# A graph network's relation layer: 832 row gathers written out instead of looped, and a table built from two node blocks at a time

### What is the reference?

```python
def relation_layer_ref(feat, weight, src, dst, etypes):    # feat [3125, 64], weight [16, 64, 64]
    h = feat[src]
    def step(m, rw):
        r, w_r = rw
        mask = jnp.where(etypes == r, 1.0, 0.0).astype(h.dtype)
        return m + mask[:, None] * (h @ w_r), None
    m, _ = jax.lax.scan(step, jnp.zeros((e, d_out)), (jnp.arange(16), weight))
    return jax.ops.segment_sum(m, dst, num_segments=3125)
...
x = _layernorm(x + relation_layer_ref(x, L2_gnn_weight, src, dst, edge_type_16))
```

### What does the change do?

Four things change in the relation layer. The loop of GpSimd over rounds of gathers is written out, so that each gather takes its indices straight from the stored list at a fixed address; the copy of 16 indices per round into a small staging tile goes away with it. The numbers 0 to 127 with which VectorE compares are first copied into PSUM bank 5. Blocks are turned in pairs (two blocks of 64 features fill 128 partitions), the weights are loaded twice, for partitions 0 to 63 and 64 to 127, and the products of the two blocks of a pair are issued one after the other on the two halves of TensorE's rows. The copying of the products out of PSUM is split between ScalarE (the first 512 columns) and VectorE (the second), with five buffers in place of three.

```diff
@@ -1054,68 +1054,75 @@
                 layernorm(core, chain, core.x[:, :, :], u)
 
 
-def gather_rows(core, pool, table, index, staged, rows, used, staged_ready, started, gathered):
+def gather_rows(core, pool, table, index, rows, used, gathered):
     nc = core.nc
-
-    def round_of_groups(r, half):
-        for slot in range(RING):
-            q = r * RING + slot
-            if not (isinstance(r, int) and r == 0):
-                pool.wait_ge(used, (q - (RING - 1)) * GROUP)
-            if slot == 0:
-                nc.gpsimd.tensor_copy(staged[:, half, :], index[:, bass.ds(q * GROUP, RING * GROUP)])                  .then_inc(staged_ready, 1)
-                pool.wait_ge(staged_ready, r + 1)
-            pool.sem_inc(started, 1)
-            for u in range(GROUP):
-                at = slot * GROUP + u
-                nc.gpsimd.indirect_dma_start(
-                    out=rows[:, slot, u, :], out_offset=None, in_=table,
-                    in_offset=bass.IndirectOffsetOnAxis(ap=staged[:, half, at:at + 1], axis=0))                  .then_inc(gathered[slot], 16)
-
-    round_of_groups(0, 0)
-    round_of_groups(1, 1)
-    with pool.Fori(1, ROUNDS // 2) as two:
-        for half in range(2):
-            round_of_groups(two * 2 + half, half)
+    for q in range(ITEMS // GROUP):
+        slot = q % RING
+        if q >= RING:
+            pool.wait_ge(used, (q - (RING - 1)) * GROUP)
+        for u in range(GROUP):
+            i = q * GROUP + u
+            nc.gpsimd.indirect_dma_start(
+                out=rows[:, slot, u, :], out_offset=None, in_=table,
+                in_offset=bass.IndirectOffsetOnAxis(ap=index[:, i:i + 1], axis=0)).then_inc(gathered[slot], 16)
 
 
 def relation_layer(core, edges, prefetch_on_sync):
+
     nc, ins = core.nc, core.ins
     with ExitStack() as stage:
         sem = lambda n: core.sem(n, stage)
         edges.load_lists(core, stage)
         lists_loaded = sem("r_lists")
-        rows, hots, staged, zeros = core.carve(
-            COUNTS_FREE, ([P, RING, GROUP, D], F32), ([P, RING, GROUP, P], F32), ([P, 2, RING * GROUP], I32),
-            ([P, BANK], F32))
-        MADE = 3
-        weights, x_t = core.sb("r_weights", [P, RELATIONS, D], F32, stage), core.sb("r_x_t", [P, PADDED], F32, stage)
+        rows, hots, zeros = core.carve(
+            COUNTS_FREE, ([P, RING, GROUP, D], F32), ([P, RING, GROUP, P], F32), ([P, BANK], F32))
+        MADE, PAIRS = 5, -(-BLOCKS // 2)
+        weights, x_t = core.sb("r_weights", [P, RELATIONS, D], F32, stage), core.sb("r_x_t", [P, PAIRS, P], F32, stage)
         made = core.sb("r_made", [P, MADE, RELATIONS * D], F32, stage)
+        work = x_t[:, :, :].rearrange("p i e -> p (i e)")[:, 0:BLOCKS * D].rearrange("p (b f) -> p b f", f=D)
         table = nc.dram_tensor("relation_table", [PADDED * RELATIONS, D], F32).ap()
         table_rows = table.rearrange("(n r) f -> n (r f)", r=RELATIONS)
-        loaded = sem("r_loaded")
-        multiplied, evacuated = sem("r_multiplied"), sem("r_evacuated")
+        loaded, turned, turned_kept = sem("r_loaded"), sem("r_turned"), sem("r_turned_kept")
+        multiplied, evacuated = sem("r_multiplied"), [sem("r_evacuated0"), sem("r_evacuated1")]
         written = [sem(f"r_written{n}") for n in range(MADE)]
         used, gathered = sem("r_used"), [sem(f"r_gathered{n}") for n in range(RING)]
-        started = sem("r_started")
-        staged_ready, hots_ready, zeros_ready = sem("r_staged"), sem("r_hots"), sem("r_zeros")
+        hots_ready, zeros_ready = sem("r_hots"), sem("r_zeros")
         summed = sem("r_summed")
-        on_tensor, on_scalar, all_copied = transposed_nodes(core, core.x, D, x_t)
-        sums = core.psum[:, 0:BLOCKS * D]
+        sums, iota, iota_ready = core.psum[:, 0:BLOCKS * D], core.bank(5)[:, 0:P], sem("r_iota")
+        IN_BANK = BANK // P
+        turned_banks = -(-PAIRS // IN_BANK)
 
         def destination_hots(slot, q):
             return nc.vector.tensor_tensor(
-                hots[:, slot, :, :], core.iota[:, :].unsqueeze(1).to_broadcast([P, GROUP, P]),
+                hots[:, slot, :, :], iota.unsqueeze(1).to_broadcast([P, GROUP, P]),
                 edges.dloc[:, bass.ds(q * GROUP, GROUP)].unsqueeze(2).to_broadcast([P, GROUP, P]), ALU.is_equal)
+
+        def rows_of(pair):
+            return 2 * D if 2 * pair + 1 < BLOCKS else D
+
+        def evacuate(engine, half):
+
+            for b in range(BLOCKS):
+                engine.wait_ge(multiplied, b + 1)
+                if b >= MADE:
+                    engine.wait_ge(written[b % MADE], 16 * (b // MADE))
+                to, of = made[:, b % MADE, half * BANK:(half + 1) * BANK], core.bank(2 * (b % 4) + half)
+                if half:
+                    nc.vector.tensor_copy(to, of).then_inc(evacuated[half], 1)
+                else:
+                    nc.scalar.activation(to, of, ACT.Copy).then_inc(evacuated[half], 1)
 
         with nc.Block() as block:
             @block.sync
             def _(sp):
-                sp.dma_start(weights[0:D, :, :], ins["w_rel"].rearrange("r i o -> i r o")).then_inc(loaded, 16)
+                for n in range(2):
+                    sp.dma_start(weights[n * D:(n + 1) * D, :, :], ins["w_rel"].rearrange("r i o -> i r o"))\
+                      .then_inc(loaded, 16)
                 sp.dma_start(edges.lists[:, :, :], edges.stored_lists).then_inc(lists_loaded, 16)
                 sp.dma_start(edges.block_of[:, :], edges.stored_blocks).then_inc(lists_loaded, 16)
                 for b in range(BLOCKS):
-                    sp.wait_ge(evacuated, b + 1)
+                    for half in range(2):
+                        sp.wait_ge(evacuated[half], b + 1)
                     sp.dma_start(table_rows[b * P:(b + 1) * P, :], made[:, b % MADE, :])\
                       .then_inc(written[b % MADE], 16)
                 prefetch_on_sync(sp)
@@ -1125,12 +1132,14 @@
                 for n in range(MADE):
                     pool.wait_ge(written[n], 16 * len(range(n, BLOCKS, MADE)))
                 pool.wait_ge(lists_loaded, 32)
-                gather_rows(core, pool, table, edges.words, staged, rows, used, staged_ready, started, gathered)
+                gather_rows(core, pool, table, edges.words, rows, used, gathered)
 
             @block.vector
             def _(dve):
                 nc.vector.memset(zeros, 0.0).then_inc(zeros_ready, 1)
+                evacuate(dve, 1)
                 dve.wait_ge(lists_loaded, 32)
+                dve.wait_ge(iota_ready, 1)
                 for slot in range(RING):
                     destination_hots(slot, slot).then_inc(hots_ready, 1)
                 with dve.Fori(1, ROUNDS) as r:
@@ -1141,34 +1150,50 @@
                 dve.wait_ge(summed, 1)
                 chain(nc.vector.tensor_tensor(core.x[:, :, :], core.x[:, :, :],
                                               sums.rearrange("p (b f) -> p b f", f=D), ALU.add))
-                work = x_t[:, 0:BLOCKS * D].rearrange("p (b f) -> p b f", f=D)
                 layernorm(core, chain, core.x[:, :, :], work)
 
             @block.scalar
             def _(act):
-                on_scalar(act)
-                for b in range(BLOCKS):
-                    act.wait_ge(multiplied, b + 1)
-                    if b >= MADE:
-                        act.wait_ge(written[b % MADE], 16 * (b // MADE))
-                    nc.scalar.activation(made[:, b % MADE, :], core.bank(2 * (b % 4), 2), ACT.Copy)\
-                      .then_inc(evacuated, 1)
+                for n in range(turned_banks):
+                    act.wait_ge(turned, n + 1)
+                    lo, hi = n * IN_BANK, min((n + 1) * IN_BANK, PAIRS)
+                    full = min(hi, BLOCKS // 2)
+                    if full > lo:
+                        nc.scalar.activation(x_t[:, lo:full, :], core.psum[:, lo * P:full * P]
+                                             .rearrange("p (i e) -> p i e", e=P), ACT.Copy).then_inc(turned_kept, 1)
+                    if hi > full:
+                        nc.scalar.activation(x_t[0:D, full, :], core.psum[0:D, full * P:hi * P], ACT.Copy)\
+                          .then_inc(turned_kept, 1)
+                evacuate(act, 0)
+                act.wait_ge(evacuated[1], BLOCKS)
+                nc.scalar.activation(iota, core.iota[:, :], ACT.Copy).then_inc(iota_ready, 1)
                 layernorm_root(core, act, BLOCKS, D)
 
             @block.tensor
             def _(pe):
-                on_tensor(pe)
-                pe.wait_ge(core.banks_copied, all_copied)
-                pe.wait_ge(loaded, 16)
-                flat = weights[0:D, :, :].rearrange("p r f -> p (r f)")
-                for b in range(BLOCKS):
-                    if b >= 4:
-                        pe.wait_ge(evacuated, b - 3)
+                for pair in range(PAIRS):
+                    height = rows_of(pair)
+                    blocks = core.x[:, 2 * pair:2 * pair + height // D, :].rearrange("p b f -> p (b f)")
```

(23 more changed lines are left out.)

### Where does the old version spend its time?

One profiled execution on the slowest core, in us unless ns is written; L12 is line 12 of the kernel. 1 busy time (PEld: TensorE's weight loads), 2 busy tenths in 40 slices (PEclk: granted clock), 3 DMA queues, 4 the chain that ended last, 5 costly groups with the idle time before them and its releaser, 6 DMA issues. The chain is left out here.

```text
span 3882.9 us, 42837 instructions
## 1 busy us (share of the span) xinstructions
PE 2622.3 (68%) x11790; PEld 1343.6 (35%) x11793; DVE 2357.9 (61%) x3786; ACT 1871.9 (48%) x2480; POOL 881.8 (23%) x948
## 2 busy tenths in 40 slices
PE   5777567643333333333378999899948899999995
PEld 3333367433333333333342333333317233333331
DVE  6989574401111111111149999999973899999996
ACT  2666523310000000000028889898942888989894
POOL 0000000057777777777700000000000000000000
PEclk9989799865555555555559999999977999999997
DMA  1343300261111111111110221203030022130200
GB/s 41 103 119 102 96 1 1 79 219 24 24 24 23 24 24 24 24 24 24 24 27 5 61 60 39 82 18 103 1 109 13 5 56 65 37 84 15 77 1 18
DMA packets 158766, 184.33 MB, mean 47 GB/s; under 512 B 30658, under 2 KB 111618, under 8 KB 158596
## 3 DMA queue, kind: packets, MB, share of 16 engines
q1 hardware_dynamic: 131980, 154.98, 13.6%
q0 software_dynamic: 26624, 27.32, 4.0%
HBM read 125.58 MB, written 56.64 MB: 47 GB/s over the span
## 5 line engine op out<-in xcount | busy, mean ns | idle before, releaser
L1435 PE MATMUL psum<-counts 128*65 128x270 f32 (+1 forms) x3200 | 1229.0, 506 | 80.0 <-DVE counts L1626 61.0
L1071 POOL DMA_INDIRECT counts<-relation_table,counts x832 | 842.2, 1012 | 285.8 <-issue 244.2
L1185 PE MATMUL psum<-counts 128*128 128x64 f32 x1664 | 408.6, 427 | 734.7 <-DMA counts<-relation_table,counts 732.9
L1626 DVE SCALAR_TENSOR_TENSOR counts<-counts 128x782 f32<-128x782 f32 x800 | 774.1, 968 | 95.7 <-ACT counts L1514 95.1
L1596 DVE SCALAR_TENSOR_TENSOR counts<-counts,a_level 128x782 f32<-128x782 f32 x768 | 789.9, 1028 | 15.6 <-DMA counts<-counts_table 5.5
L1514 ACT ACTIVATE counts<-psum,a_src 128x782 f32<-128x782 f32 x800 | 721.0, 901 | 136.5 <-PE psum L1424 135.7
L1107 DVE TENSOR_TENSOR counts<-iota,item_lists 128x512 f32<-128x512 f32 x208 | 143.8, 692 | 1031.8 <-PE psum L1185 1026.9
L1507 ACT ACTIVATE psum<-counts,a_src 128x782 f32<-128x782 f32 x800 | 732.8, 916 | 24.4
L1185 PEld LDWEIGHTS psum<-counts 128*128 128x128 f32 x1664 | 370.5, 328 | 773.4 <-issue 773.4
L1435 PEld LDWEIGHTS psum<-counts 128*65 128x65 f32 x3200 | 376.5, 137 | 750.3 <-issue 561.7
L732 ACT ACTIVATE stat<-stat,eps 128x25 f32<-128x25 f32 (+1 forms) x6 | 1.9, 318 | 1254.7 <-DVE stat L722 1254.7
(11 more groups left out here) (281 smaller groups left out, 1629.9 us busy)
## 6 DMA issues: line engine op xcount, KB each, us to landing
counts<-counts_table SPq DMA_DIRECT2D x200, 391.0 KB, 3.8
counts_table<-count_staging SPq DMA_DIRECT2D x25, 1600.0 KB, 7.1
counts<-relation_table,counts POOLq DMA_INDIRECT x832, 2.5
relation_table<-r_made SPq DMA_DIRECT2D x25, 512.0 KB, 2.6
counts<-a_dst_rows SPq DMA_DIRECT2D x32, 391.0 KB, 3.6
stored_lists<-counts SPq DMA_DIRECT2D x1, 832.0 KB
item_lists<-stored_lists SPq DMA_DIRECT2D x1, 832.0 KB
x_nodes<-in_x SPq DMA_DIRECT2D x1, 800.0 KB, 4.4
```

The lines of the kernel that those rows point to most:

```text
L1071: nc.gpsimd.indirect_dma_start(out=rows[:, slot, u, :], out_offset=None, in_=table, in_offset=bass.IndirectOffsetOnAxis(ap=staged[:, half, ...
L1185: nc.tensor.matmul(core.psum[:, bass.ds(blocks[u] * D, D)], hots[:, slot, u, :], rows[:, slot, u, :], start=False, stop=True, skip_group_c ...
L1435: last = nc.tensor.matmul(sums_psum[:, lo:hi], att.values[:, j, u % HEADS, :], att.expd[:, n % WEIGHT_RING, lo:hi], start=(j == 0), stop=( ...
L1626: nc.vector.scalar_tensor_tensor(expd, expd, HUGE, att.slices[:, g % SLICE_RING, :], ALU.min, ALU.mult).then_inc(weighted, 1)
```

### What were the times without the change?

| | us |
|---|---|
| three runs | 3884.62, 3922.49, 3925.84 |
| median | 3922.49 |
| profiled execution, its own time | 3884.61 |
| its span in the profile | 3882.9 |
| granted TensorE clock, mean over the span | 0.792 of full |

### Did it help?

Run time went down by 3.1%.

The changed kernel takes 3778.11 us (median of ten runs, 3776.87 to 3783.24) against 3888.17 us for the kernel before (ten runs, the three above among them): a ratio of 0.9692 with a 95% interval of 0.9658 to 0.9725. Some runs of the kernel before, two of the first three among them, took about 40 us longer than the rest, which is why its median above was 3922 us.

A forecast was written before the change was run, and what follows sets the result against it. GpSimd's issue of gathers was taken to bound the relation layer. Savings of 45 + 36 + 11 = 92 us led from 3885 us to about 3790 us, from 3922 us to about 3830 us; 3808 us was taken, between 3768 and 3842 us.

The forecast's parts named there:

- What bounds the stretch: Relation layer: GpSimd sets the pace, waiting only for its own issue between gathers; 0.95 us a gather, 0.30 us a gap.
- 45 us for the stretched gathers: GpSimd's 832 gathers: of 52 us stretching, say 45 us return when one operand of VectorE's comparison lies in PSUM.
- 36 us for the index copies: GpSimd in the relation layer: 10.3 us of copies and 41.3 us idle behind them, less about 16 us of ordinary gaps.
- 11 us for the table: Relation table: overlapped products let writes set the end, about 8 us less; half the turns and first index copy, about 3 us.
- The other side: Loading 832 written-out gathers widens gaps to 0.50 us: 166 us more, about 3990 us; slower by over 1% had chance 0.03.
- The starting point: Time before the change: profiled 3885 us leads to about 3790 us, median 3922 us to about 3830 us; 3808 us taken.
- the forecast sum of 92 us: Whole saving in the relation layer: 45 + 36 + 11 us, up to 100 us if all stretching goes.
- the two low terms: The relation layer's 45 us for stretched gathers and 36 us for index copies.

### Why was the prediction right?

The forecast was 3808 us, between 3768 and 3842 us, faster; measured were 3778.11 us. Point by point:

- **What bounds the stretch.** It was said that GpSimd's issue of gathers sets the pace and that what is taken from it comes off the time. So it was: the stretch of gathers shrank by 99.4 us, and the whole span by 105.1 us.
- **The main cause: two things between and within GpSimd's gathers.** Of the 99.4 us, 57.1 us are shorter gathers and 42.3 us shorter gaps. A gather that met a VectorE comparison of two SBUF operands was held until the comparison ended; with one operand in PSUM that is gone. That change alone brings the kernel before 48 us (3836.32 us against 3884.70 us); undone in the changed kernel it costs 62 us (3840.49 us). With the old loop of gathers put back, together with its index copies and all that stood beside them, the changed kernel takes 3826.12 us, 48 us more; with the old table stage 3785.80 us, 8 us more. The parts are not independent: where there are index copies, 153 of the 832 gathers are longer than 1.05 us, and 197 where there are none.
- **45 us for the stretched gathers.** The forecast took 832 gathers at 0.95 us, 790 us, from the 842 us recorded and expected most of the difference back. The mechanism was right, the size low: the gathers' busy time fell by 57.1 us. Of this 49.3 us are the stretching, as the kernel before shows with nothing but the numbers moved to PSUM (792.9 us of gathers instead of 842.2 us). The other 7.8 us, which the forecast did not have, come with the indices read straight from the long list (a median of 0.944 us a gather instead of 0.952 us); why, no run shows.
- **36 us for the index copies.** The forecast took the copies and the idle time behind them, less ordinary gaps. Gaps and copies fell by 42.3 us; the forecast missed four gaps of 2.0 us. More important, the wait was put down to the copies. With the copies alone put back into written-out code the changed kernel took 3794.16 us, 16 us more; with one semaphore increment ahead of every group of gathers as well, and so between each copy and the next gather, 3827.99 us, as much as with the old loop (3826.12 us). What was removed was mainly that increment (`pool.sem_inc(started, 1)` in the diff), which the forecast did not name: with it the next gather started 0.78 us after the copy, without it 0.27 us. That the term came near its size is luck in this respect: the change took out the copies and the increment together.
- **11 us for the table.** The forecast had 8 us from the writes and 3 us from fewer turns and the first index copy. The stretch to the first gather fell by 10.8 us. The products of the two row halves overlap (26.4 us on TensorE instead of 43.2 us), and the writes to HBM set the end, as forecast: from 765.05 us on every copy out of PSUM waits for one. The DMA moved near 420 GB/s for most of the stretch, above the 383 GB/s that the forecast took.
- **The other side.** The written-out code was feared to widen the gap from 0.30 us to 0.50 us. All 831 gaps between gathers are 0.30 or 0.31 us, with no exception, although the instructions loaded in that stretch are 0.06 MB, against 0.02 MB with the loop put back. The time that the forecast named for this case is off: its 166 us on top of 3808 us make 3974 us and not 3990 us.
- **The starting point.** 3808 us lay between a sum from 3885 us and one from 3922 us; the median of the kernel before over ten runs is 3888.17 us. From there the forecast sum of 92 us gives 3796 us. So of the 30 us by which the forecast was high, 12 us come from the starting point and 18 us from the two low terms (12 us and 6 us).

The Trainium skill states the rule for the first cause, on the page "SBUF — State Buffer", section "Who interferes with whom": a VectorE instruction with two SBUF inputs contends with a GpSimd instruction that reads SBUF, and one with at most one SBUF input outside the two-port modes does not. By that rule the stretching would go whichever operand is moved, and the runs agree: 785.1 us of gathers with the numbers in PSUM, 785.1 us with the destinations there, 850.8 us with both in SBUF.

### What carries over to other kernels?

Where GpSimd issues gathers one after the other, look in its timeline for those that are longer than the rest and for what VectorE does just then; moving one of two SBUF operands to PSUM cost nothing on VectorE here (692 ns before and after). Read what stands between two instructions of the pacing engine, down to semaphore increments that nobody waits for, before a gap is put down to the visible work beside it. Writing the code out lost nothing here, but the loop cost nothing either (1088.2 us from first to last gather with it, 1088.1 us with the same instructions written out): what helped was what went away with it.

### What did the runs show of the hardware that was not expected?

**A gather is held only if the comparison was there first, and only until it ends.** In the changed kernel with the numbers 0 to 127 back in SBUF, two comparisons that ended at 1403.45 and 1408.87 us were followed by ends of the gathers 0.83 and 0.82 us later, some 0.12 us less than a gather alone takes. In that run all 196 gathers that started during a comparison are longer than 1.05 us, and none of the 49 that were already running when one started. A gather that started 0.33 us ahead of the comparison was not longer, and nor was the comparison, as the timeline of the kernel before shows:

```profile
1414.50 0.95 POOL L1071 DMA_INDIRECT counts<-relation_table,counts  x1 [0.30 <-issue]
1414.83 0.69 DVE L1107 TENSOR_TENSOR counts<-iota,item_lists 128x512 f32<-128x512 f32 x1 [4.69 <-PE psum L1185]
```

The page "SBUF — State Buffer" of the Trainium skill, in the section "SBUF: two separate sides", says that whichever starts first holds the shared ports for its whole instruction and the other blocks fully. For a comparison that came first the rows agree; this gather, though, did not hold up the comparison, which kept its 0.69 us, as did all those of the run above that started during a gather.

**A semaphore increment behind a copy can cost far more than it lasts.** In the run with the old loop put back the 208 increments (on line 1068) take 17 ns each:

```profile
L1068 POOLq EVENT_SEMAPHORE  x208: 17/17/17, 786.9 to 1861.2; - x104
```

With one of them 0.78 us pass between a copy and the gather behind it, without it 0.27 us; both were written-out code with constants. The kernel before showed this already in its second round, which is outside its loop:

```profile
819.95 0.20 POOL L1066 COPY counts<-item_lists 128x16 int32<-128x16 int32 x1
820.94 0.98 POOL L1071 DMA_INDIRECT counts<-relation_table,counts  x1 [0.78 <-POOL counts L1066]
```

Ahead of the 156 groups that have no copy the same increment leaves the gap at 0.30 or 0.31 us. Behind a copy it is the increment that waits for the copy's end; why that makes the gather start so late, and whether an increment without this wait would do the same, the runs don't show. Nor do they show what the four long gaps are: they come 208 gathers apart in the kernels with copies, with 2.0 us where the increment is there and 0.51 us where it is not, and are absent where there are no copies.
